# Linear attention, first half of a head: two output tiles behind the next block product, turned values ahead of it

## The chip, the cores and the metric

One core of a Trainium2 chip runs the whole program. The metric is the device time of one execution in microseconds, from the first to the last instruction with what lies around them; smaller is better. In the tables and rows PE is TensorE's matmul unit, PEld its weight loads, DVE VectorE, ACT ScalarE, POOL GpSimd, SP the engine that issues most DMAs.

## What is computed

Two post-norm transformer layers over 1024 tokens (two sequences of 512) of width 512. The first has softmax attention and a feed-forward layer whose weights come from a codebook; the second has linear attention with decay and a feed-forward layer with integer weights. The change touches the linear attention alone. For each of its 32 heads, cut to what matters:

```python
qkv = silu(x @ qkv_w.T)                    # per head: q, k, v, each [2, 512, 128]
step over blocks of 32 tokens:
    scores = (q_blk @ k_blk.T) * diag_decay
    intra  = scores @ v_blk
    inter  = (q_blk * q_decay) @ kv
    kv     = kv * block_decay + (k_blk * k_decay).T @ v_blk
    out    = intra + inter
attn   = all heads side by side            # [2, 512, 32 * 128]
normed = norm_w * attn * rsqrt(mean(attn ** 2) + 1e-5)
gate   = sigmoid(x @ gate_w.T)
result = (gate * normed) @ out_w.T         # [2, 512, 512]
```

The kernel computes a head's output as one product of a 512 x 512 lower triangle of decayed scores with the values, for each of the two sequences, instead of the scan over blocks.

## The kernel before, in words

Everything in this stage is float32 made of two parts: a rounded "high" part (ScalarE writes it) and the rest, a "low" part (a subtraction on VectorE, or on GpSimd for weights). Each product is then three matmuls, high x high, high x low and low x high (`three`, lines 401 to 403).

**Heads.** `body(h)` is written out for each engine and runs for h = 0, 1, in a loop for 2 to 30, and for 31 and 32. A body makes the projections of head h and at the same time the attention of head a = h - 1 and the last output tiles of head a - 1. The order on each engine is by hand. The engines meet through counting semaphores alone: `e.wait_ge(c["o_added"], n)` holds an engine, and all that is behind it in its own order, until that count is reached.

**Projections.** The four projections of a head, for two sequences, are made in two groups g (keys and queries in the first half of the body, values and gate in the second) by seven block products `p1` to `p7`, each of six 512-column matmuls. `p1`, `p6`, `p7`, `p4` accumulate into one PSUM bank, `X_B`, in this order, and ScalarE copies the bank out between them (`copy(g, h, 0..2)`, line 1678): `p6`, `p7` and `p4` each wait for the copy of the product before (semaphore `copied`). `p5` and `p3` go to bank `Z_B`, `p2` to `Y2_B`; VectorE adds these banks to the copies (`add`, line 1858), and `p3` waits for the add that frees `Z_B`.

**Attention.** For a sequence b: `turn_values(a, b)` transposes the values by four 128-column matmuls with the identity (line 1518) into bank `V_B`; `values_high` (ACT, line 1692) and `values_low` (DVE, line 1866) split them. `scores(a, b, piece)` makes the score triangle in three pieces, of 512, 384 and 256 + 128 columns. VectorE multiplies each by the decays (`scores_scaled`, line 1879; piece 2 takes two instructions), ScalarE rounds it (`scores_high`, line 1701), and VectorE subtracts (`scores_low`, line 1886, both operands in SBUF). `values(a, b)` multiplies scores and values, 12 matmuls into bank `Y_B`. ScalarE squares it (line 1708), VectorE applies the gate (`gated`, line 1895), ScalarE rounds (`out_high`, line 1715) and VectorE subtracts (`out_low`, line 1899, both operands in SBUF).

**Output tiles.** `out_tile(a, b, i)` projects 128 tokens, three 512-column matmuls, into bank `O_B`. All tiles use that one bank, so tile i waits until VectorE has added tile i - 1 to the sum (`add_output`, line 1827, semaphore `o_added`):

```python
def out_tile(a, b, i, bank=O_B, ring=1):
    ...
    if late(o * 4 + i, ring):
        e.wait_ge(c["o_added"], o * 4 + i + 1 - ring)
```

**GpSimd** makes the sums of weight blocks (`weight_sums`, lines 2008 to 2012) and their low parts (`weights_low`, line 2017) for the next products, the decays (`decays`, line 2025, which waits until all eight scalings of the head before are done) and the running sum of squares (`square_sum`, line 2030). In the first half of a body its order is `weight_sums(1, h)`, `weights_low(1, h)`, `square_sum(a, 0)`, `decays(h)`, `weight_sums(0, h + 1)`.

**SP** issues the loads of weights, decays and output weights a head ahead.

Of the kernel before, what the change touches and what calls it, by code (L numbers as in the profile page):

```python
# [144 lines left out]
def build(nc, x, w_q, w_k, w_v, w_o, codebook, book_rows, idx, picked_idx, picked_rows, qkv_w, out_w, gate_w, norm_w,  # L145
          decay, wf_gate, wf_up, wf_down, scales, out, wdram, phases="ABCD"):
    ctx = ExitStack()
    with ctx:
# [1178 lines left out]
        if "C" in phases:  # L1327
# [118 lines left out]
            def c_tensor(e):  # L1446
# [123 lines left out]
                def body(h):  # L1570
                    units, attend, old = not is_int(h, HEADS), late(h, 1), late(h, 2)
                    a = h - 1
                    if not units:
                        tail(a)
                        return
                    if attend:
                        turn_values(a, 0)
                    p1(0, h)
                    if old:
                        out_tile(a - 1, 1, 0)  # L1580
                    p2(0, h)
                    if is_int(h, 0):
                        turn_sums(0, 4)
                    if attend:
                        scores(a, 1, 0)
                        scores(a, 1, 1)
                        values(a, 0)
                    p5(0, h)
                    if old:
                        out_tile(a - 1, 1, 1)  # L1590
                    if is_int(h, 0):
                        turn_sums(4, 8)
                    p6(0, h)
                    if is_int(h, 0):
                        turn_sums(8, 10)
                    if attend:
                        scores(a, 1, 2)
                    if old:
                        out_tile(a - 1, 1, 2)
                    p7(0, h)  # L1600
                    if attend:
                        turn_values(a, 1)
                    if old:
                        out_tile(a - 1, 1, 3)
                    p4(0, h)
                    p3(0, h)

                    if attend:
                        values(a, 1)
                    p1(1, h)  # L1610
                    if attend:
                        out_tile(a, 0, 0)
                    p2(1, h)
                    scores(h, 0, 0)
                    scores(h, 0, 1)
                    p5(1, h)
                    if attend:
                        out_tile(a, 0, 1)
                    p6(1, h)
                    scores(h, 0, 2)  # L1620
                    if attend:
                        out_tile(a, 0, 2)
                    p7(1, h)
                    if attend:
                        out_tile(a, 0, 3)
                    p4(1, h)
                    p3(1, h)
# [46 lines left out]
            def c_scalar(e):  # L1674
# [54 lines left out]
                def body(h):  # L1729
                    units, attend = not is_int(h, HEADS), late(h, 1)  # L1730
                    a = h - 1
                    if attend:
                        values_high(a, 0)
                    if units:
                        if attend:
                            e.wait_ge(c["part_ready"], h * 4)
                        if is_int(h, 0):
                            weights_high(e, 0, 0, 2)
                        copy(0, h, 0, kq[:, K0, :])
                        if is_int(h, 0):  # L1740
                            sums_high(0, 8)
                        weights_high(e, 1, h, 0)
                        weights_high(e, 1, h, 1)
                        e.wait_ge(c["summed"], h * 6 + 1)
                        nonlinear(ACT.Silu, kq[:, K0, :])
                        part_high(h, 0, 1, k_h[:, 0, :], kq[:, K0, :])
                        weights_high(e, 1, h, 2)
                    if attend:
                        squares(a, 0)
                        scores_high(a, 1, 0)  # L1750
                        scores_high(a, 1, 1)
                        out_high(a, 0)
                    if units:
                        copy(0, h, 1, kq[:, K1, :])
                        if is_int(h, 0):
                            sums_high(8, 10)
                    if attend:
                        scores_high(a, 1, 2)
                    if units:
                        copy(0, h, 2, kq[:, Q1, :])  # L1760
                    if attend:
                        values_high(a, 1)
                    if units:
                        e.wait_ge(c["x_made"], h * 8 + 4)
                        nonlinear(ACT.Silu, kq[:, Q0, :], banks[X_B][:])
                        part_high(h, 1, 2, q_h[:, 0, :], kq[:, Q0, :])
                        e.wait_ge(c["summed"], h * 6 + 2)
                        nonlinear(ACT.Silu, kq[:, Q1, :])
                        if attend:
                            e.wait_ge(c["s_made"], a * 6 + 6)  # L1770
                        part_high(h, 2, 3, q_h[:, 1, :], kq[:, Q1, :])
                    if attend:
                        o_high(a)
                    if units:
                        e.wait_ge(c["summed"], h * 6 + 3)
                        nonlinear(ACT.Silu, kq[:, K1, :])
                        part_high(h, 3, 4, k_h[:, 1, :], kq[:, K1, :])

                    if attend:
                        squares(a, 1)  # L1780
                    if units:
                        if attend:
                            e.wait_ge(c["v_turned"], a * 2 + 2)
                        copy(1, h, 0, cv_whole[:, 0, :])
                    if attend:
                        out_high(a, 1)
                    if units:
                        if not is_int(h, HEADS - 1):
                            weights_high(e, 0, h + 1, 0)
                            weights_high(e, 0, h + 1, 1)  # L1790
                        e.wait_ge(c["summed"], h * 6 + 4)
                        nonlinear(ACT.Silu, cv_whole[:, 0, :])
                        scores_high(h, 0, 0)
                        scores_high(h, 0, 1)
                        if not is_int(h, HEADS - 1):
                            weights_high(e, 0, h + 1, 2)
                        copy(1, h, 1, cv_whole[:, 1, :])
                        scores_high(h, 0, 2)
                        if attend:
                            e.wait_ge(c["y_done"], a * 2 + 2)  # L1800
                        copy(1, h, 2, gate_f[:, 1, :])
                        e.activation(sigmoid_of_eps, eps[:], ACT.Sigmoid)
                        e.wait_ge(c["summed"], h * 6 + 5)
                        nonlinear(ACT.Sigmoid, gate_f[:, 1, :])
                        e.wait_ge(c["x_made"], h * 8 + 8)
                        nonlinear(ACT.Sigmoid, gate_f[:, 0, :], banks[X_B][:])
                        e.wait_ge(c["summed"], h * 6 + 6)
                        nonlinear(ACT.Silu, cv_whole[:, 1, :])
# [20 lines left out]
            def c_vector(e):  # L1829
# [77 lines left out]
                def body(h):  # L1907
# [18 lines left out]
                    if attend:  # L1926
                        gated(a, 0)
                        scores_low(a, 1, 0)
                        scores_low(a, 1, 1)
                    if old and units:  # L1930
                        add_output(e, a - 1, 1, 1, O_B)
                    if attend:
                        out_low(a, 0)
                        scores_scaled(a, 1, 2)
                    if old and units:
                        add_output(e, a - 1, 1, 2, O_B)
                    if attend:
                        scores_low(a, 1, 2)
                    if units:
                        add(kq[:, Q1, :], Z_B, h * 6 + 3, "z_made", h * 4 + 1)  # L1940
                        if old:
                            add_output(e, a - 1, 1, 3, O_B)
                    if attend:
                        values_low(a, 1)
                    if units:
                        low(h, 1, q_l[:, 0, :], kq[:, Q0, :], q_h[:, 0, :])
                        low(h, 2, q_l[:, 1, :], kq[:, Q1, :], q_h[:, 1, :])
                    else:
                        for i in range(1, CHUNKS):
                            add_output(e, a - 1, 1, i, TAIL_O[i])  # L1950
# [205 lines left out]
```

## Time and profile before

| | |
|---|---|
| median of 3 runs | 3028.25 us (3017.39 to 3029.55) |
| the profiled execution | 3028.52 us, span 3026.7 us |
| TensorE (matmul) busy | 2885.0 us, 95% of the span |
| TensorE weight loads busy | 2504.5 us, 83% |
| VectorE busy | 2119.3 us, 70% |
| GpSimd busy | 1854.5 us, 61% |
| ScalarE busy | 1373.4 us, 45% |
| TensorE's mean granted clock | 0.981 |

The span runs from the first to the last instruction of the profiled execution, and its time is 1.8 us more. A matmul's record is longer than the slot it takes, because matmuls are pipelined: the distance from one start to the next is what counts. The linear attention lies between about 1705 and 2800 us of the span.

### The profile page before, as it was taken

What the parts mean: (1) busy time and instruction counts of PE and PEld (TensorE: products, weight loads), DVE (VectorE), ACT (ScalarE), POOL (GpSimd) and SP (SyncE); (2) the same over time, 40 slices, a digit from 0 to 9 for tenths busy, and PEclk for the clock granted to TensorE, in tenths of its full rate; (3) what the DMA queues carried; (4) which work ended last, traced back from release to release, by engine and by line L of the source; (5) the groups of instructions that cost most, each with busy time, mean ns of one, the idle gap of its engine ahead of it and who ended that gap; (6) DMA issues with size and microseconds to landing.
All of it is one profiled execution on the core that took longest, in us unless ns stands there. A gap on an engine that the chain in (4) does not pass through costs nothing.

```text
span 3026.7 us, 61541 instructions
## 1 busy us (share of the span) xinstructions
PE 2885.0 (95%) x21852; PEld 2504.5 (83%) x21852; DVE 2119.3 (70%) x4128; ACT 1373.4 (45%) x2543; POOL 1854.5 (61%) x1798
## 2 busy tenths in 40 slices
PE   7999999999799999999999899999999999999898
PEld 6888888888599998989997688888888888887786
DVE  4676666766667777767776677777777777777656
ACT  3444444544322222222221566666676666666322
POOL 7777777777777777777772555555555555553000
PEclk9999999999899999999999899999999999999899
DMA  3121111110133333322321111111111111110111
GB/s 97 39 45 24 23 44 38 44 17 10 42 97 91 87 84 87 86 81 80 89 74 40 42 49 42 48 45 45 42 49 42 49 45 45 43 47 18 53 52 36
DMA packets 173494, 159.61 MB, mean 53 GB/s; under 512 B 53168, under 2 KB 137264, under 8 KB 173328
## 3 DMA queue, kind: packets, MB, share of 16 engines
q1 hardware_dynamic: 117552, 91.06, 10.1%
q10 hardware_dynamic: 15552, 56.63, 5.4%
q0 software_dynamic: 40224, 9.60, 4.0%
q8 instruction: 117, 1.92, 0.3%
q14 instruction: 49, 0.40, 0.0%
HBM read 150.50 MB, written 6.68 MB: 52 GB/s over the span
## 4 chain that ended last, share of the span: by engine, by line
PE 86%; DVE 9%; issue 2%; ACT 2%; DMA 0%; DVEq 0%; SPq 0%; ACTq 0%
PE bank L401 22%; PE bank L403 21%; PE bank L402 21%; PE bank L970 18%; PE bank L562 2%; DVE rounded_c L1886 2%; DVE bf_code L1226 1%; DVE acc L1145 1%; PE bank L1518 1%; DVE plain_c L1895 1%; DVE plain_c L1827 1%; ACT plain_c L1708 1%; DVE stats L246 1%; PE bank L319 1%; DVE plain_code L1236 0%
## 5 line engine op out<-in xcount | busy, mean ns | idle before, releaser
L789 POOL DMA_INDIRECT gathered_rows<-in_codebook_dram,codes_at x1232 | 1221.1, 991 | 377.0 <-issue 375.2
L970 PEld LDWEIGHTS bank<-bf_code 128*128 128x128 bf16 x10560 | 594.0, 98 | 23.8 <-issue 20.0
L970 PE MATMUL bank<-bf_code 128*128 128x128 bf16 x10560 | 602.8, 220 | 10.5 <-DVE bf_code L1226 10.5
L401 PE MATMUL bank<-rounded_c 128*128 128x512 f32 (+3 forms) x1152 | 422.4, 367 | 41.3 <-DVE plain_c L1827 32.1
L2017 POOL TENSOR_TENSOR rounded_c<-plain_c,rounded_c 128x512 fp32r<-128x512 f32 (+2 forms) x192 | 293.0, 1539 | 236.1 <-ACT rounded_c L1666 236.1
L403 PE MATMUL bank<-rounded_c 128*128 128x512 f32 (+3 forms) x1152 | 417.1, 362 | 0.0
L402 PE MATMUL bank<-rounded_c 128*128 128x512 f32 (+3 forms) x1152 | 416.9, 362 | 0.0
L401 PEld LDWEIGHTS bank<-rounded_c 128*128 128x128 f32 x1152 | 218.0, 189 | 93.6 <-DVE plain_c L1827 36.4
L401 PE MATMUL bank<-rounded_a 128*128 128x512 f32 (+3 forms) x768 | 275.8, 359 | 10.8 <-DVE rounded_a L733 8.3
L1097 ACT ACTIVATE fp_code<-plain_code,row_shift 128x1024 f16<-128x1024 int32 x110 | 126.1, 1147 | 349.3 <-DVE bf_code L1226 280.9
L402 PE MATMUL bank<-rounded_a 128*128 128x512 f32 (+3 forms) x768 | 268.4, 349 | 0.0
L403 PE MATMUL bank<-rounded_a 128*128 128x512 f32 (+3 forms) x768 | 268.3, 349 | 0.0
L402 PEld LDWEIGHTS bank<-rounded_c 128*128 128x128 f32 x1152 | 218.2, 189 | 32.7
L403 PEld LDWEIGHTS bank<-rounded_c 128*128 128x128 f32 x1152 | 218.2, 189 | 32.7
L1236 DVE TENSOR_TENSOR plain_code<-bank,plain_code 128x512 f32<-128x512 f32 x220 | 150.8, 686 | 130.8 <-PE bank L970 129.1
L2030 POOL TENSOR_TENSOR plain_c<-plain_c 128x512 f32<-128x512 f32 x64 | 97.3, 1521 | 205.4 <-ACT plain_c L1708 205.4
L401 PE MATMUL bank<-x_hi,rounded_c 128*128 128x512 f32 x512 | 208.5, 407 | 3.3 <-POOL rounded_c L2017 1.8
L1886 DVE TENSOR_TENSOR rounded_c<-plain_c,rounded_c 128x384 fp32r<-128x384 f32 (+1 forms) x192 | 202.9, 1083 | 2.0 <-ACT rounded_c L1701 2.0
L1858 DVE TENSOR_TENSOR plain_c<-plain_c,bank 128x512 f32<-128x512 f32 x192 | 131.4, 685 | 101.9 <-PE bank L403 80.7
L403 PE MATMUL bank<-x_hi,rounded_c 128*128 128x512 f32 x512 | 201.7, 394 | 0.0
L402 PE MATMUL bank<-x_lo,rounded_c 128*128 128x512 f32 x512 | 201.1, 393 | 0.0
L1226 DVE TENSOR_SCALAR bf_code<-fp_code,row_number 128x1024 bf16<-128x1024 f16 x440 | 188.4, 489 | 0.0
(158 smaller groups left out, 5884.8 us busy)
## 6 DMA issues: line engine op xcount, KB each, us to landing
plain_code<-in_picked_rows_dram ACTq DMA_DIRECT2D x108, 512.0 KB
plain_c<-in_qkv_w_dram SPq DMA_DIRECT2D x96, 256.0 KB, 3.0
gathered_rows<-in_codebook_dram,codes_at POOLq DMA_INDIRECT x1232
plain_a<-in_w_q_dram SPq DMA_DIRECT2D x8, 1024.0 KB, 5.4
plain_a<-in_w_o_dram SPq DMA_DIRECT2D x8, 1024.0 KB, 5.5
plain_c<-in_gate_w_dram SPq DMA_DIRECT2D x32, 256.0 KB, 3.1
plain_c<-in_decay_dram SPq DMA_DIRECT2D x32, 256.0 KB, 2.6
plain_c<-in_out_w_dram SPq DMA_DIRECT2D x32, 256.0 KB, 2.5
```

The costliest lines, as they stand in the source:

```text
L401: e.matmul(out_ap, l_hi, r_hi, start=start, stop=False, skip_group_check=read_between)
L402: e.matmul(out_ap, l_hi, r_lo, start=False, stop=False, skip_group_check=read_between)
L403: return e.matmul(out_ap, l_lo, r_hi, start=False, stop=stop, skip_group_check=read_between)
L789: e.indirect_dma_start(gathered_rows[0:m, t % 2, k, c * CODE:(c + 1) * CODE], None, codebook, bass.IndirectOffsetOnAxis(ap=codes_at[0:m, t ...
L970: op = e.matmul(banks[G_BANK + q % PICK_RING][:, g * P:(g + 1) * P], row_hot[:, q // 2 % 2, b, at:at + P], part[:, b, :], start=(b == 0 an ...
L1097: e.activation(spread[:, p % 2, :], row_codes[:, p % 2, :].bitcast(I32), ACT.Identity, bias=row_shift[:, 0:1], scale=1.0 / LO).then_inc(pi ...
L1226: op = e.tensor_scalar(row_hot[:, p % 2, b, :], spread[:, p % 2, :], row_number[:, b:b + 1], None, ALU.is_equal)
L1236: e.tensor_tensor(masked_f[:, q % 2, :].rearrange("p (g k l) -> p g k l", g=ROUND, k=CODE), banks[G_BANK + q % PICK_RING][:].rearrange("p ...
L1858: e.tensor_tensor(dst, dst, banks[bank][:], ALU.add).then_inc(c["summed"], 1)
L1886: e.tensor_tensor(s_l[:, at:at + w], s_f[:, at:at + w], s_h[:, at:at + w].bitcast(F32), ALU.subtract).then_inc(c["s_ready"], 1)
L2017: e.tensor_tensor(cw_lo[g][:, blocks, :, :].rearrange("p w c n -> p (w c n)"), src(g), cw_hi[g][:, blocks, :, :].rearrange("p w c n -> p ( ...
L2030: e.tensor_tensor(sum_sq[:, b, :], sum_sq[:, b, :], square, ALU.add).then_inc(c["sq_done"], 1)
```

## The change

Three orders change, in the first half of `body(h)`.

- TensorE: `turn_values(a, 1)` moves from behind `p7` to ahead of it. `out_tile(a - 1, 1, 2)` moves from ahead of `p7` to behind it, and `out_tile(a - 1, 1, 3)` from ahead of `p4` to behind it.
- ScalarE: `values_high(a, 1)` moves ahead of the copy of `p7` (`copy(0, h, 2)`).
- VectorE: `scores_scaled(a, 1, 2)` moves ahead of `add_output` of tile 1, and `scores_low(a, 1, 2)` ahead of `out_low(a, 0)` and `add_output` of tile 2. `values_low(a, 1)` moves ahead of `add_output` of tile 3.

No operation is added or removed, and GpSimd's and SP's orders stay.

```diff
@@ TensorE, body(h)
                     if attend:
                         scores(a, 1, 2)
+                        turn_values(a, 1)
+                    p7(0, h)
                     if old:
                         out_tile(a - 1, 1, 2)
-                    p7(0, h)
-                    if attend:
-                        turn_values(a, 1)
+                    p4(0, h)
                     if old:
                         out_tile(a - 1, 1, 3)
-                    p4(0, h)
                     p3(0, h)
@@ ScalarE, body(h)
                     if attend:
                         scores_high(a, 1, 2)
+                        values_high(a, 1)
                     if units:
                         copy(0, h, 2, kq[:, Q1, :])
-                    if attend:
-                        values_high(a, 1)
@@ VectorE, body(h)
                         scores_low(a, 1, 1)
+                        scores_scaled(a, 1, 2)
                     if old and units:
                         add_output(e, a - 1, 1, 1, O_B)
                     if attend:
+                        scores_low(a, 1, 2)
                         out_low(a, 0)
-                        scores_scaled(a, 1, 2)
                     if old and units:
                         add_output(e, a - 1, 1, 2, O_B)
-                    if attend:
-                        scores_low(a, 1, 2)
                     if units:
                         add(kq[:, Q1, :], Z_B, h * 6 + 3, "z_made", h * 4 + 1)
+                    if attend:
+                        values_low(a, 1)
+                    if units:
                         if old:
                             add_output(e, a - 1, 1, 3, O_B)
-                    if attend:
-                        values_low(a, 1)
```

## Rows read from the trace of the kernel before

**Rows 1.** The page, the chain that ended last, shares by engine

```profile
PE 86%; DVE 9%; issue 2%; ACT 2%; DMA 0%; DVEq 0%; SPq 0%; ACTq 0%
```

**Rows 2.** Windows view, one stretch: PE, PEld, DVE, ACT, POOL busy, clock, DMA

```profile
1740.00:2770.00 1030.00, 997.58 (x4857) 834.59 (x4857) 759.12 (x1155) 699.98 (x1184) 575.54 (x503) 1.00 0.16 44
```

**Rows 3.** Waits of TensorE and its weight loads: total us, times, longest

```profile
PE bank L401 <- DVE plain_c L1827: 32.1, 30, 1.1
...
PEld bank L401 <- ACT plain_c L1678: 14.6, 32, 1.5
```

**Rows 4.** Timeline of TensorE, one head's first half: start us, us

```profile
2208.78 0.28 PE L402 MATMUL bank<-rounded_c 128*128 128x128 f32 x1
...
2208.89 0.27 PE L403 MATMUL bank<-rounded_c 128*128 128x128 f32 x1
...
2210.24 0.50 PE L401 MATMUL bank<-rounded_c 128*128 128x512 f32 x1 [1.07 <-DVE plain_c L1827]
...
2211.03 0.39 PE L401 MATMUL bank<-rounded_c 128*128 128x512 f32 x1
...
2212.40 0.60 PE L1518 MATMUL bank<-identity,plain_c 128*128 128x128 f32 x4
...
2212.75 0.48 PE L401 MATMUL bank<-rounded_c 128*128 128x512 f32 x1
...
2213.07 0.39 PE L402 MATMUL bank<-rounded_c 128*128 128x512 f32 x1
...
2216.27 0.39 PE L401 MATMUL bank<-rounded_c 128*128 128x512 f32 x1
```

**Rows 5.** Timeline of TensorE, the same head's second half

```profile
2228.76 0.40 PE L403 MATMUL bank<-rounded_c 128*128 128x512 f32 x1
...
2229.85 0.50 PE L401 MATMUL bank<-rounded_c 128*128 128x512 f32 x1
```

**Rows 6.** Timeline of VectorE, the same head; first line by a narrower window

```profile
2206.51 1.52 DVE L1886 TENSOR_TENSOR rounded_c<-plain_c,rounded_c 128x512 fp32r<-128x512 f32 x1
...
2206.51 3.07 DVE L1886 TENSOR_TENSOR rounded_c<-plain_c,rounded_c 128x512 fp32r<-128x512 f32 x2
2209.51 0.67 DVE L1827 TENSOR_TENSOR plain_c<-plain_c,bank 128x512 f32<-128x512 f32 x1
2210.11 0.68 DVE L1899 TENSOR_TENSOR rounded_c<-plain_c,rounded_c 128x512 fp32r<-128x512 f32 x1
2210.71 0.61 DVE L1879 TENSOR_TENSOR plain_c<-bank,plain_c 128x256 f32<-128x256 f32 x2
2211.91 0.94 DVE L1886 TENSOR_TENSOR rounded_c<-plain_c,rounded_c 128x384 fp32r<-128x384 f32 x1
...
2227.07 0.62 DVE L1879 TENSOR_TENSOR plain_c<-bank,plain_c 128x256 f32<-128x256 f32 x2 [0.18 <-PE bank L403]
```

**Rows 7.** Timeline of GpSimd, the same head; last line by a narrower window

```profile
2205.07 2.40 POOL L2017 TENSOR_TENSOR rounded_c<-plain_c,rounded_c 128x1024 fp32r<-128x1024 f32 x1 [1.92 <-ACT rounded_c L1666]
2207.43 1.74 POOL L2030 TENSOR_TENSOR plain_c<-plain_c 128x512 f32<-128x512 f32 x1
2211.39 1.04 POOL L2025 TENSOR_TENSOR plain_c<-plain_c 128x512 f32<-128x512 f32 x1 [2.23 <-DVE plain_c L1879]
...
2212.39 1.05 POOL L2008 TENSOR_TENSOR plain_c<-plain_c 128x256 f32<-128x256 f32 x1
```

**Rows 8.** Timeline of ScalarE, the same head

```profile
2208.57 0.60 ACT L1678 ACTIVATE plain_c<-bank 128x512 f32<-128x512 f32 x1 [1.23 <-PE bank L403]
2211.35 0.53 ACT L1701 ACTIVATE rounded_c<-plain_c 128x384 fp32r<-128x384 f32 x1 [2.19 <-DVE plain_c L1879]
2212.59 0.60 ACT L1678 ACTIVATE plain_c<-bank 128x512 f32<-128x512 f32 x1 [0.72 <-PE bank L403]
2213.09 0.59 ACT L1692 ACTIVATE rounded_c<-bank 128x512 fp32r<-128x512 f32 x1
```

**Rows 9.** One line's durations in ns, min/median/max, 1740 to 2770 us

```profile
L1827 DVE TENSOR_TENSOR plain_c<-plain_c,bank x237: 673/680/689, 1741.0 to 2767.6; 128x512 f32<-128x512 f32 x119
```

More of the change, by code:

```diff
@@ L1932, in body @@
                     if attend:
+                        scores_low(a, 1, 2)
                         out_low(a, 0)
-                        scores_scaled(a, 1, 2)
                     if old and units:
                         add_output(e, a - 1, 1, 2, O_B)
-                    if attend:
-                        scores_low(a, 1, 2)
                     if units:
                         add(kq[:, Q1, :], Z_B, h * 6 + 3, "z_made", h * 4 + 1)
-                        if old:
-                            add_output(e, a - 1, 1, 3, O_B)
                     if attend:
@@ L1945, in body @@
                     if units:
+                        if old:
+                            add_output(e, a - 1, 1, 3, O_B)
                         low(h, 1, q_l[:, 0, :], kq[:, Q0, :], q_h[:, 0, :])
```

## The prediction

> **What bounds the kernel now.** First the page: the chain that ended last lies on TensorE for 86% of the span [rows 1], so a time is gained or lost where TensorE waits. Then the windows view of the linear attention's steady part: of 1030 us TensorE is busy 997.6, VectorE 759, ScalarE 700, GpSimd 576, at a granted clock of 1.00 [rows 2]. No other engine is near full, and what can be won there by better order is about the 32.4 us that TensorE stands idle. The waits view says which wait that is: 32.1 us in 30 pieces of at most 1.1 us, all on VectorE's line 1827, `add_output` [rows 3]. One head's timeline shows the place. The third score piece's last product starts at 2208.89; the next product, the first of `out_tile(a-1, 1, 2)`, starts at 2210.24 [rows 4]. It needs the projection bank, which `add_output` of tile 1 frees at 2209.51 + 0.67 = 2210.18; TensorE follows 0.06 later [rows 4, 6]. VectorE reaches that add only after two score subtractions of 1.52 us and, by 2206.51 + 3.07, to 2209.58 [rows 6].
>
> That head repeats: 30 waits with one greatest length are 30 heads, numbers 2 to 31. So I work out one head and multiply by 30.
>
> **What the change removes.** A 128-column product takes a slot of 2208.89 - 2208.78 = 0.11, so that, free of the wait, TensorE would go on at 2209.00 instead of 2210.24: 1.24. The first product after the wait takes 0.10 more than its slot: the output tile lasts 2211.03 - 2210.24 = 0.79, against 0.69 for three products at the rate of a block product, (2212.40 - 2211.03)/6 = 0.23 [rows 4]. Together 1.34 per head.
>
> **What TensorE does in the new order.** From 2209.00:
> - `turn_values` takes 2212.75 - 2212.40 = 0.35 and the product behind it 0.32 instead of 0.23 [rows 4]. Its data are long ready. `p7` so starts at 2209.35. It needs ScalarE's copy of `p6`, over at 2208.57 + 0.60 = 2209.17 [rows 8]: the turn, moved here, covers that copy. `p7`'s last product starts at 2210.59, its slot ends at 2210.82.
> - `out_tile` 2 needs `add_output` of tile 1. VectorE now does the two scalings of the third piece ahead of it, at 2209.51; they last 0.61, to 2210.12, and an add ends 0.60 behind the operation before it (2210.18 against 2209.58) [rows 6]: 2210.72. TensorE could start at 2210.78 and is free at 2210.82. The old wait is gone, by 0.04 only; the tile ends at 2211.51.
> - `p4` needs the copy of `p7`, which had the turn and a tile (0.35 + 0.69) as cover, and now has one tile. The second half of the head already has this very order, and there the weight loads wait on the copy, 14.6 us in 32 pieces [rows 3]: `p4` starts 2229.85 - 2228.76 = 1.09 after `p7`'s last product [rows 5]. So 2210.59 + 1.09 = 2211.68. ScalarE has one thing more in front of the copy, `values_high`: the score rounding of the third piece can start at 2210.15 (0.035 behind the scaling, as now) and takes 0.53, `values_high` 0.59, and each starts about 0.1 before the one before it ends (2213.09 against 2212.59 + 0.60) [rows 8]. That puts the copy at 2211.08 or so instead of 2211.02; I add 0.07: `p4` at 2211.75. New wait: 0.24, and 0.10 for its first product. Its slot ends at 2211.75 + 1.47 = 2213.23.
> - `out_tile` 3 needs `add_output` of tile 2, and that is the term which decides. VectorE now has `scores_low` of the third piece and `out_low` in front of it.
>
> **The price of those two subtractions.** Both read two SBUF operands, and so do GpSimd's operations beside them. The rows show that such pairs do not run together. The subtraction that starts at 2206.51 ends 0.55 after GpSimd's 2205.07 + 2.40 = 2207.47; GpSimd's next, begun 2207.43, lasts 1.74 and not 1.04 as another of its size; and the second subtraction, queued while it waited, ends at 2209.58, 0.41 after GpSimd's 2209.17. At 2211.91 one is held until 2212.43, ends 0.42 later, and GpSimd's next (begun 2212.39) ends 0.59 behind that [rows 6, 7]. They take turns, whole instruction by whole instruction. Adds that read PSUM are free of it: 673 to 689 ns throughout [rows 9].
>
> In the new order the scalings end at 2210.12. `decays` on GpSimd follows 0.08 later as now, 2210.20 to 2211.23. `scores_low` has its operand at 2210.71, so it is behind, and ends at 2211.23 + 0.42 = 2211.65. GpSimd's first weight sum has been waiting since 2211.19, and `out_low` queues at 2211.57: by the turns above GpSimd is next, to 2212.24 (0.59), then `out_low`, to 2212.80 (0.55). `add_output` of tile 2 ends 0.60 later, 2213.40, and `out_tile` 3 starts at 2213.45 in place of 2213.23: 0.22, and 0.10 for its first product. Bounds: if `out_low` is not held, it takes its 0.60 slot and this wait is nothing; if GpSimd puts one more operation in front, it is 0.59 more. I take one turn, because the pair of rows at 2207.43 is the same situation.
>
> The Trainium skill, "SBUF — State Buffer", section "Who interferes with whom", states the same as a rule: a VectorE instruction with two SBUF inputs and a GpSimd instruction that reads SBUF exclude each other for a whole instruction, and issue order decides who blocks. It speaks against this change, since it puts `out_low` beside GpSimd's weight sums, and the trace agrees (the 1.52 and 0.94 us subtractions). By it the sum below comes to 3008.7 us, without it to 2998.8.
>
> **The sum.** `out_tile` 3 at 2213.45 takes 0.79, `p3` 1.37; `values(a, 1)` starts at 2215.61 where it now starts at 2216.27 [rows 4]. `p3`'s own need, the Q1 add, lies 0.6 behind `add_output` of tile 2, at 2214.0, ahead of `p3`'s 2214.24. So 1.34 removed, 0.34 and 0.32 given back, 0.66 to 0.68 left. I keep 0.66.
>
> The second half runs as before, 0.66 earlier. ScalarE and VectorE come out of the first half about 1.7 earlier, which only adds slack; `out_low(a, 1)` may then meet GpSimd's rounding and be held some 0.2, which the 0.18 that VectorE stands waiting for TensorE at 2227.07 takes up [rows 6]. No DMA is moved past another: the decay and output-weight loads on SP's queue are released about a microsecond earlier, for a use a head later. Heads 0, 1 and 32 lack the old tiles and change by tenths.
>
> 30 x 0.66 = 19.8 us. From the profiled execution's 3028.5 us (span 3026.7), which lies on the median of 3028.25, that gives **3008.7 us**.
>
> **Rivals.**
> - *VectorE keeps its turn*: `out_low` follows `scores_low` without GpSimd between. Then only the 0.34 at `p4` is given back: 30 x 0.99 = 29.7, 2998.8 us. Against it: 2207.43.
> - *One GpSimd operation more gets ahead* of `out_low`: 0.59 later, 0.07 left per head, 3026.4 us: no change. For it, GpSimd queues its next before the last ends (2212.39 against 2212.43) [rows 7]; against it, in just that place the waiting subtraction went first.
> - *Slower*: GpSimd's weight sums, four in a row, all go ahead of `out_low`. Three more of 0.59 are 1.77; 0.66 - 1.77 = -1.11, times 30: 3061.8 us. It decides as soon as `out_low` ends later than 2213.46, 0.66 behind my place for it. Nothing in the trace shows two GpSimd operations passing a waiting subtraction.
> - *The wait is not removed*: were the scalings to last 0.1 longer, `out_tile` 2 would wait a little again; each tenth there moves `p4` only beyond the 0.24 that it waits anyway. It stays inside the first case.
>
> **Numbers.** My case 0.67, VectorE keeps its turn 0.13, one more operation ahead or a like loss 0.13, slower 0.07. My case alone is 3008.7 with 3004 to 3013: ±0.1 us per head on the copy and the turns is ±3, and executions differ by as much again. Two in ten are left out if the range goes from 2997, which takes in the second case, to 3017. Faster or slower than 0.5% (15 us, about what a measurement of this kernel can tell from no change) means below 3013 or above 3043. Most of my case (0.58) and all of the second lie below 3013: faster 0.70; same 0.09 + 0.13 and a little of the last, 0.23; slower 0.07.
>
> **What would show it.** In the new profile: no wait of 1.1 at `out_tile` 2; `p4` of the first half 1.09 to 1.2 behind `p7`'s last product; `out_low` some 1.2 us long instead of 0.68, with the first weight sum of GpSimd ending 0.55 ahead of its end; `out_tile` 3 waiting 0.1 to 0.3 on line 1827; head period shorter by 0.66. A plain `out_low` of 0.7 would mean the second case; one of 1.8 or more, the third or worse. The prediction is also wrong if the second half gains a wait that it lacks now.

## The result, and the profile after

The changed kernel takes 3030.64 us (median of 18 runs, 3024.04 to 3042.07) against 3022.83 us before (18 runs, 3017.39 to 3030.41). The ratio is 1.0025, with an interval of 1.0014 to 1.0035: a quarter of a per cent slower, where I had forecast 0.65% faster. The profiled execution has 3037.10 us, with a span of 3035.3.

The page's chain that ended last, shares by engine, VectorE's up from 9% to 13%; answers to [rows 1]:

```profile
PE 78%; DVE 13%; issue 6%; ACT 2%; DMA 0%; DVEq 0%; SPq 0%; ACTq 0%
```

The windows view of the linear attention's steady part, with the columns of [rows 2]:

```profile
1740.00:2770.00 1030.00, 997.09 (x4806) 817.88 (x4805) 802.73 (x1141) 691.85 (x1174) 606.07 (x500) 1.00 0.16 44
```

The waits of TensorE there; answers to [rows 3]:

```profile
PE bank L401 <- DVE plain_c L1825: 30.6, 29, 1.1
```

TensorE is as busy as before (997.1 us against 997.6) and again loses some 30 us to `add_output` (now line 1825). VectorE is busy 803 us instead of 759 and GpSimd 606 instead of 576, though neither has an operation more. The wait was not removed but put elsewhere, and something makes two engines' instructions longer (an instruction that is held counts as busy).

**One head, TensorE's timeline** (start, duration, line, operation); answers to [rows 4, 5]:

```profile
2212.82 0.28 PE L403 MATMUL bank<-rounded_c 128*128 128x128 f32 x1
...
2214.54 0.39 PE L403 MATMUL bank<-rounded_c 128*128 128x512 f32 x1
...
2214.77 0.42 PE L401 MATMUL bank<-rounded_c 128*128 128x512 f32 x1
...
2215.63 0.50 PE L401 MATMUL bank<-rounded_c 128*128 128x512 f32 x1
...
2216.89 0.40 PE L403 MATMUL bank<-rounded_c 128*128 128x512 f32 x1
...
2217.37 0.50 PE L401 MATMUL bank<-rounded_c 128*128 128x512 f32 x1
...
2219.54 0.39 PE L401 MATMUL bank<-rounded_c 128*128 128x512 f32 x1
...
2233.49 0.50 PE L401 MATMUL bank<-rounded_c 128*128 128x512 f32 x1 [1.06 <-DVE plain_c L1825]
...
2237.03 0.60 PE L1518 MATMUL bank<-identity,plain_c 128*128 128x128 f32 x4
```

The first half did what was predicted. `turn_values` follows the third score piece at once (not shown in a row), `out_tile` 2 starts at 2214.77 right behind `p7`'s last product, `p4` 1.09 behind it (2215.63 - 2214.54), and `out_tile` 3 at 2217.37, 0.48 behind `p4`'s last product where 0.23 is free running. From the third piece's last product to `values(a, 1)` it is 2219.54 - 2212.82 = 6.72 us, and it was 2216.27 - 2208.89 = 7.38 [rows 4]: 0.66 won, the predicted figure.

The loss is in the second half: `out_tile(a, 0, 3)` starts at 2233.49, after a wait of 1.06. From `values(a, 1)` to the next head it is 2237.03 - 2219.54 = 17.49, and it was 2232.70 - 2216.27 = 16.43 (the row of 2232.70 is below): 1.06 lost. Not shown in rows: a head takes 35.15 us instead of 34.77, medians over the heads.

**VectorE and GpSimd in the first half**; answers to [rows 6, 7]. VectorE:

```profile
2214.64 0.94 DVE L1884 TENSOR_TENSOR rounded_c<-plain_c,rounded_c 128x384 fp32r<-128x384 f32 x1
...
2215.50 1.22 DVE L1897 TENSOR_TENSOR rounded_c<-plain_c,rounded_c 128x512 fp32r<-128x512 f32 x1
...
2216.65 0.67 DVE L1825 TENSOR_TENSOR plain_c<-plain_c,bank 128x512 f32<-128x512 f32 x1
```

GpSimd:

```profile
2214.13 1.04 POOL L2022 TENSOR_TENSOR plain_c<-plain_c 128x512 f32<-128x512 f32 x1 [1.03 <-DVE plain_c L1877]
...
2215.12 2.20 POOL L2005 TENSOR_TENSOR plain_c<-plain_c 128x256 f32<-128x256 f32 x2
```

`out_low` (line 1897) is held as predicted, 1.22 us for 0.68, with GpSimd's first weight sum between it and `scores_low`, and the add of tile 2 behind it ends at 2217.32, 0.05 ahead of `out_tile` 3.

**The second half.** VectorE after (the 0.69 us line is by a narrower window that holds only the first of the two):

```profile
2226.27 1.15 DVE L1877 TENSOR_TENSOR plain_c<-bank,plain_c 128x512 f32<-128x512 f32 x2
...
2228.34 0.69 DVE L1825 TENSOR_TENSOR plain_c<-plain_c,bank 128x512 f32<-128x512 f32 x1 [0.93 <-PE bank L403]
...
2228.95 0.69 DVE L1884 TENSOR_TENSOR rounded_c<-plain_c,rounded_c 128x512 fp32r<-128x512 f32 x1
...
2228.95 3.36 DVE L1884 TENSOR_TENSOR rounded_c<-plain_c,rounded_c 128x512 fp32r<-128x512 f32 x2
```

GpSimd after, the subtraction for 1024 columns of the next head's weights:

```profile
2229.06 2.83 POOL L2014 TENSOR_TENSOR rounded_c<-plain_c,rounded_c 128x1024 fp32r<-128x1024 f32 x1 [0.84 <-ACT rounded_c L1665]
```

The same place before, VectorE and GpSimd:

```profile
2225.07 0.69 DVE L1827 TENSOR_TENSOR plain_c<-plain_c,bank 128x512 f32<-128x512 f32 x1
...
2225.67 1.22 DVE L1886 TENSOR_TENSOR rounded_c<-plain_c,rounded_c 128x512 fp32r<-128x512 f32 x2
```

```profile
2226.71 2.44 POOL L2017 TENSOR_TENSOR rounded_c<-plain_c,rounded_c 128x1024 fp32r<-128x1024 f32 x1 [0.84 <-ACT rounded_c L1666]
```

The two score subtractions take 3.36 us where they took 1.22. VectorE is done with its scalings at 2227.42 and then stands (waits, with all that is behind it in its order) 0.93 us in front of the add of output tile 1, until TensorE has made that tile. The subtractions, queued behind the add, start at 2228.95. GpSimd's long subtraction starts at 2229.06. The first gets through in 0.69, GpSimd is next until 2231.89, and the second subtraction ends 0.42 behind it, at 2232.31. The scalings of the third piece and the add of tile 2 follow, and TensorE goes on with tile 3 at 2233.49. GpSimd's start hangs on VectorE's scalings, by way of ScalarE's roundings of the scores and then of the weights; the pair's start hangs on TensorE. Before, VectorE reached that add late and did not stand there, the pair started at 2225.67 and was done by 2226.89, and GpSimd came at 2226.71. Counted from the start of `values(a, 1)`, the pair starts where it did (2228.95 - 2219.54 = 9.41, before 2225.67 - 2216.27 = 9.40), and GpSimd 0.92 sooner (9.52 for 10.44).

### The profile page after: what moved, and what is told of

It is laid out like the page before. It is cut to its first block, busy times and chain, and to the rows that moved or that the text cites. A ratio compares the mean times of both kernels' runs of the same rounds, so it can differ in the third digit from the quotient of the medians.

```text
span 3035.3 us, 61541 instructions
## 1 busy us (share of the span) xinstructions
PE 2890.9 (95%) x21852; PEld 2493.4 (82%) x21852; DVE 2173.5 (72%) x4128; ACT 1370.8 (45%) x2543; POOL 1895.3 (62%) x1798
## 4 chain that ended last, share of the span: by engine, by line
PE 78%; DVE 13%; issue 6%; ACT 2%; DMA 0%; DVEq 0%; SPq 0%; ACTq 0%
PE bank L401 19%; PE bank L403 18%; PE bank L402 18%; PE bank L970 18%; DVE rounded_c L1884 3%; PE bank L562 2%; DVE plain_c L1825 2%; DVE bf_code L1226 1%; DVE plain_c L1877 1%; DVE acc L1145 1%; DVE plain_c L1893 1%; ACT plain_c L1707 1%; DVE stats L246 1%; DVE plain_code L1236 0%; PE bank L1518 0%
## 5 line engine op out<-in xcount | busy, mean ns | idle before, releaser
L2014 POOL TENSOR_TENSOR rounded_c<-plain_c,rounded_c 128x512 fp32r<-128x512 f32 (+2 forms) x192 | 308.3, 1619 | 273.6 <-ACT rounded_c L1665 273.6
L1884 DVE TENSOR_TENSOR rounded_c<-plain_c,rounded_c 128x384 fp32r<-128x384 f32 (+1 forms) x192 | 248.2, 1319 | 2.0 <-ACT rounded_c L1700 2.0
L1856 DVE TENSOR_TENSOR plain_c<-plain_c,bank 128x512 f32<-128x512 f32 x192 | 131.1, 683 | 90.4 <-PE bank L403 86.7
L1825 DVE TENSOR_TENSOR plain_c<-plain_c,bank 128x512 f32<-128x512 f32 x256 | 172.8, 676 | 28.1 <-PE bank L403 27.8
```

The source lines that it names most:

```text
L1825: e.tensor_tensor(proj[:, t, :], proj[:, t, :], banks[bank][:], ALU.add).then_inc(c["o_added"], 1)
L1856: e.tensor_tensor(dst, dst, banks[bank][:], ALU.add).then_inc(c["summed"], 1)
L1884: e.tensor_tensor(s_l[:, at:at + w], s_f[:, at:at + w], s_h[:, at:at + w].bitcast(F32), ALU.subtract).then_inc(c["s_ready"], 1)
L2014: e.tensor_tensor(cw_lo[g][:, blocks, :, :].rearrange("p w c n -> p (w c n)"), src(g), cw_hi[g][:, blocks, :, :].rearrange("p w c n -> p ( ...
```

## The experiments

The theory after this reading: the second half is slow because the pair of score subtractions and GpSimd's long subtraction, which take turns, now meet; and they meet because VectorE and ScalarE arrive early while the pair itself is kept back by an add that waits for TensorE. Its rivals: VectorE's stand of 0.93 us is the cause by itself; TensorE's or VectorE's new order slows the second half in some other way.

"Head" is the distance from one head's first `turn_values` to the next head's in the timeline of TensorE, a median over the heads. Each ratio is to runs of the kernel before that were made together with that kernel's (their medians lie between 3022.8 and 3024.4 us).

| kernel | median us | ratio to before, interval | head, us |
|---|---|---|---|
| the change | 3030.64 | 1.0025 (1.0014 to 1.0035) | 35.15 |
| pair first | 3002.79 | 0.9925 (0.9906 to 0.9945) | 34.10 |
| rounding held | 3003.71 | 0.9932 (0.9911 to 0.9953) | 34.09 |
| rounding short | 3002.32 | 0.9922 (0.9894 to 0.9950) | 34.09 |
| scaling twice | 2999.17 | 0.9923 (0.9893 to 0.9954) | 34.10 |
| VectorE as before | 3065.93 | 1.0136 (1.0118 to 1.0154) | 36.43 |
| VectorE's order alone | 3047.86 | 1.0076 (1.0049 to 1.0103) | 35.50 |
| pair first on before | 3045.51 | 1.0070 (1.0046 to 1.0094) | 35.49 |
| pair first, `out_low` later | 3003.14 | 0.9925 (0.9898 to 0.9951) | 34.16 |
| pair first, `out_low` behind Q1 | 2991.66 | 0.9897 (0.9877 to 0.9917) | 33.75 |

**Pair first.**

```diff
-                    if attend:
-                        add_output(e, a, 0, 1, bank(1))
                     if units:
                         scores_low(h, 0, 0)
                         scores_low(h, 0, 1)
+                    if attend:
+                        add_output(e, a, 0, 1, bank(1))
+                    if units:
                         scores_scaled(h, 0, 2)
```

> The changed kernel with VectorE's add_output(a, 0, 1) moved behind scores_low(h, 0, 0) and scores_low(h, 0, 1). Theory (turn-taking): in the changed kernel VectorE stands 0.93 us for output tile 1 in front of these two subtractions, so that they start at the same moment as GpSimd's 2.4 us rounding of the next weights and take 3.36 us instead of 1.22. Out of the add's shadow they run ahead of GpSimd in about 1.2 us, the wait of 1.06 at output tile 3 goes, and the head takes 34.1 us (35.15 in the changed kernel, 34.77 before): some 20 us less than before, about 3002. Rival (the stand of 0.93 itself makes VectorE late): the same direction, but only 0.9 back, 34.2. Rival (TensorE's order in the second half is at fault): stays at 35.1.

VectorE in the second half of one head:

```profile
2250.73 1.58 DVE L1884 TENSOR_TENSOR rounded_c<-plain_c,rounded_c 128x512 fp32r<-128x512 f32 x2 [0.23 <-ACT rounded_c L1700]
```

The pair takes 1.58, where 1.2 was expected: not shown in a row, its first subtraction lasts 1.11, held by GpSimd's shorter subtraction before the long one, and the second is under way when the long one comes at 2252.14. The head is 34.10 and the time 3002.8, as expected. The rival with TensorE's order falls; that of the stand does not yet, since the stand went too.

**Rounding held.** GpSimd waits until the pair is done; VectorE's order stays.

```diff
-                def weights_low(g, h):
+                def weights_low(g, h, scores_done=None):
                     for piece, (blocks, src) in enumerate(W_PIECES):
                         e.wait_ge(cw_hi_done[g], h * 3 + piece + 1)
+                        if piece == 2 and scores_done is not None:
+                            e.wait_ge(c["s_ready"], scores_done)
...
-                        weights_low(0, h + 1)
+                        weights_low(0, h + 1, h * 6 + 2)
```

> The changed kernel with one wait more: GpSimd holds the third rounding subtraction of the next head's key and query weights until the two score subtractions of this half are done. VectorE's order, with the add in front, stays. Theory (turn-taking): the pair takes 1.2 us instead of 3.36 although VectorE still stands 0.9 us for output tile 1; the wait at output tile 3 goes and the head takes 34.1 us, about 3002 in all. Rival (VectorE's stand of 0.93 is the cause): stand and wait both stay, head 35.1, time as the changed kernel.

VectorE, then GpSimd:

```profile
2247.50 0.69 DVE L1825 TENSOR_TENSOR plain_c<-plain_c,bank 128x512 f32<-128x512 f32 x1 [0.92 <-PE bank L403]
...
2248.11 1.16 DVE L1884 TENSOR_TENSOR rounded_c<-plain_c,rounded_c 128x512 fp32r<-128x512 f32 x2
```

```profile
2249.34 2.40 POOL L2016 TENSOR_TENSOR rounded_c<-plain_c,rounded_c 128x1024 fp32r<-128x1024 f32 x1 [1.97 <-DVE rounded_c L1884]
```

The stand of 0.92 is still there, the pair takes 1.16, GpSimd goes behind it, and the head is 34.09. So the stand itself costs TensorE nothing; the meeting does. Not shown in rows: in these two runs and in the next two, `values(a, 1)` to the next head is 16.44 us, which is what it was before the change (16.43).

**Rounding short.**

```diff
+                        part, rest = src(g), blocks
+                        if short and piece == 2:
+                            rest = slice(WS1, WS1 + 1)
+                            part = cw_sum[:, 0, :]
...
-                        weights_low(0, h + 1)
+                        weights_low(0, h + 1, True)
```

> The changed kernel in which that third rounding subtraction covers 256 of its 1024 columns in heads 1 to 31; the low parts of the other columns stay those of head 0, so part of the weights' low half is left out. Theory (turn-taking): GpSimd holds VectorE for 0.7 instead of 2.4 us, the pair takes about 1.7 us, the wait at output tile 3 goes, head 34.1 us, about 3002. Rival (VectorE's stand for tile 1): head stays at 35.1.

VectorE, then GpSimd:

```profile
2251.11 1.70 DVE L1884 TENSOR_TENSOR rounded_c<-plain_c,rounded_c 128x512 fp32r<-128x512 f32 x2
```

```profile
2251.23 1.16 POOL L2018 TENSOR_TENSOR rounded_c<-plain_c,rounded_c 128x256 fp32r<-128x256 f32 x1 [0.84 <-ACT rounded_c L1665]
```

The two still meet, GpSimd 0.12 behind the pair's start, but the hold is shorter: 1.70 for the pair, as expected. The second subtraction again ends 0.42 behind GpSimd's (2252.81 and 2252.39). VectorE has time for a hold of this length: the head is 34.09. So the price of the meeting hangs on how long GpSimd's instruction is.

**Scaling twice.**

```diff
                     for j, col in blocks:
                         n = SEQ - j * P
+                        if not b and piece == 0:
+                            e.tensor_tensor(s_l[:, 0:n], banks[S_BANKS[piece]][:, col:col + n],
+                                            dec[:, 0:n], ALU.mult)
```

> The changed kernel in which VectorE does the 512-column scaling of the second half's first score piece twice, the first time into a buffer that is overwritten later: 0.6 us of work added to each head, nothing left out. Theory (the loss is a meeting of two engines that came early): VectorE's stand for output tile 1 shrinks from 0.93 to 0.33, the rounding on ScalarE and so GpSimd's subtraction come 0.6 later, the score pair starts at the same moment as before, now well ahead of GpSimd, and takes 1.2 us; the wait at tile 3 goes: head 34.1, about 3002, faster for more work. Rival (VectorE is simply too full in the second half): the added 0.6 goes onto the wait, head 35.2 to 35.7, 3032 or more.

VectorE, then GpSimd:

```profile
2242.98 0.69 DVE L1878 TENSOR_TENSOR rounded_c<-bank,plain_c 128x512 fp32r<-128x512 f32 x1
...
2245.05 0.69 DVE L1825 TENSOR_TENSOR plain_c<-plain_c,bank 128x512 f32<-128x512 f32 x1 [0.33 <-PE bank L403]
...
2245.66 1.16 DVE L1887 TENSOR_TENSOR rounded_c<-plain_c,rounded_c 128x512 fp32r<-128x512 f32 x2
```

```profile
2246.37 2.71 POOL L2017 TENSOR_TENSOR rounded_c<-plain_c,rounded_c 128x1024 fp32r<-128x1024 f32 x1 [1.45 <-ACT rounded_c L1665]
```

With the added scaling (2242.98, 0.69) VectorE stands 0.33, the pair starts at 2245.66 and is done at 2246.82, and GpSimd, 0.6 later with ScalarE, begins at 2246.37, 0.71 behind the pair's start instead of 0.11, so that the second subtraction is under way first. The kernel is 31 us faster than the change by the medians, for more work. VectorE was not too full in this half; it was early.

**Which part makes it early: VectorE as before.** The changed kernel with the third hunk of the diff taken back.

```diff
                         scores_low(a, 1, 1)
-                        scores_scaled(a, 1, 2)
                     if old and units:
                         add_output(e, a - 1, 1, 1, O_B)
                     if attend:
-                        scores_low(a, 1, 2)
                         out_low(a, 0)
+                        scores_scaled(a, 1, 2)
...
```

> The changed orders of TensorE and ScalarE with VectorE's order as before. Theory: the third piece's scalings then end at 2211.3 in the clock of the head shown before, the score rounding and the turned values' rounding stand in front of the copy of p7, and p4 waits 1.4 us instead of 0.35: first half about 0.2 us longer than before. VectorE and ScalarE come out of it no earlier, so that the second half's score pair is 1.2 us and there is no wait at output tile 3. Head 34.9 to 35.1, time 3027 to 3034. Rival (the second half's wait comes from TensorE's order): wait at tile 3 there too, head 36 or more, over 3055.

TensorE's timeline of one head, its two long waits:

```profile
2236.71 0.50 PE L401 MATMUL bank<-rounded_c 128*128 128x512 f32 x1 [1.22 <-ACT plain_c L1677]
...
2254.65 0.50 PE L401 MATMUL bank<-rounded_c 128*128 128x512 f32 x1 [1.05 <-DVE plain_c L1825]
```

The wait of `p4` came, 1.22 where 1.4 was expected, though the first half lost about 0.5 and not 0.2 (not shown in a row). But the second half's wait at tile 3 is there too, 1.05 us, in 23 of 30 heads. That was the rival's outcome, and I had thought that the wait needed VectorE's order. It comes with TensorE's and ScalarE's new orders, which this run has together; neither was run alone.

Of the seven heads without it, one is the last, which has no next weights. The other six are an experiment of their own. One of them, VectorE (`out_low(a, 1)`, the pair) and GpSimd (the first two subtractions for the next weights, then the long one):

```profile
2066.73 1.80 DVE L1897 TENSOR_TENSOR rounded_c<-plain_c,rounded_c 128x512 fp32r<-128x512 f32 x1
...
2070.12 1.15 DVE L1884 TENSOR_TENSOR rounded_c<-plain_c,rounded_c 128x512 fp32r<-128x512 f32 x2
```

```profile
2066.69 2.44 POOL L2015 TENSOR_TENSOR rounded_c<-plain_c,rounded_c 128x512 fp32r<-128x512 f32 x2 [0.79 <-ACT rounded_c L1665]
...
2071.24 2.41 POOL L2015 TENSOR_TENSOR rounded_c<-plain_c,rounded_c 128x1024 fp32r<-128x1024 f32 x1 [2.11 <-ACT rounded_c L1665]
```

And the head of the waits above, where the wait is there:

```profile
2246.82 0.69 DVE L1897 TENSOR_TENSOR rounded_c<-plain_c,rounded_c 128x512 fp32r<-128x512 f32 x1
...
2250.10 3.36 DVE L1884 TENSOR_TENSOR rounded_c<-plain_c,rounded_c 128x512 fp32r<-128x512 f32 x2
```

```profile
2246.84 2.53 POOL L2015 TENSOR_TENSOR rounded_c<-plain_c,rounded_c 128x512 fp32r<-128x512 f32 x2 [0.80 <-ACT rounded_c L1665]
```

In the first of these heads GpSimd starts 0.04 ahead of `out_low(a, 1)`, in the second 0.02 behind it (over the heads: 0.01 to 0.04 ahead in the six, from 0.01 ahead to 0.03 behind in the 23). Where GpSimd is first, `out_low` is held and takes 1.80 instead of 0.69. VectorE then comes to its scalings and to the add about 1.2 us later and does not stand there; GpSimd's long subtraction, which hangs on those scalings, comes later too, 1.12 behind the pair's start (2071.24 and 2070.12). The pair takes 1.15 instead of 3.36, and the head is 1.0 us shorter (35.43 against 36.42, not shown in rows). One hold that makes VectorE late saves the costlier one.

**VectorE's order alone**, on the kernel before: the third hunk of the diff and nothing else.

> The kernel before with VectorE's new order alone, TensorE's and ScalarE's as before. Theory: output tile 2, still ahead of p7, waits 0.6 longer for its add, which now stands behind the scalings, head 35.3 to 35.5. p4 still ends late, one tile nearer to the second values product, so VectorE and ScalarE reach the second half as late as in the kernel before: no wait at the second half's output tile 3, and the score pair there 1.2 us. Rival (VectorE's own reorder makes it early there): the wait at tile 3 appears, head 36.4.

TensorE's only long wait in a head, and VectorE's pair in the second half:

```profile
2254.70 0.50 PE L401 MATMUL bank<-rounded_c 128*128 128x512 f32 x1 [1.60 <-DVE plain_c L1827]
```

```profile
2270.34 1.21 DVE L1886 TENSOR_TENSOR rounded_c<-plain_c,rounded_c 128x512 fp32r<-128x512 f32 x2
```

As expected: tile 2 waits 1.60 instead of 1.07, the pair takes 1.21, and tile 3 does not wait. With the run before it, this says that VectorE's new order is not what brings VectorE and ScalarE early. By the rows it is TensorE, which makes `p4` earlier against `values(a, 1)`. After the change `out_tile` 3 stands between `p4` and `p3`; from `p4`'s last product to `values(a, 1)` it is 2219.54 - 2216.89 = 2.65 us, and before it was 2216.27 - 2214.68 = 1.59. The queries and keys, for which ScalarE and VectorE wait on `p4`, come 1.06 earlier in the clock of the second half. Not shown in rows: that distance is 2.6 to 2.7 us in the run with VectorE's old order as well, and 1.60 in this one. The rows of before (the second is the next head's `turn_values`):

```profile
2214.68 0.39 PE L403 MATMUL bank<-rounded_c 128*128 128x512 f32 x1
...
2232.70 0.60 PE L1518 MATMUL bank<-identity,plain_c 128*128 128x128 f32 x4
```

**Pair first on the kernel before.** The same edit as in the first experiment.

> The kernel before the change with only the reorder that mended the changed kernel: add_output(a, 0, 1) behind the two score subtractions. Theory: in the kernel before VectorE reaches that add late and does not stand there, and the pair already takes 1.2 us, so there is nothing to win; the add now ends at about 2227.4 in the clock of the head shown before, while TensorE wants tile 2 at 2226.86: a new wait of 0.6, head 35.3 to 35.5, some 15 to 20 us slower than before. Rival (the reorder is good by itself, whatever the first half does): faster than before, head 34.5 or less.

TensorE's waits in one head:

```profile
2250.93 0.50 PE L401 MATMUL bank<-rounded_c 128*128 128x512 f32 x1 [1.07 <-DVE plain_c L1827]
...
2268.25 0.50 PE L401 MATMUL bank<-rounded_c 128*128 128x512 f32 x1 [0.50 <-DVE plain_c L1827]
```

The old wait of 1.07 stays and a new one of 0.50, near the 0.6 expected, stands at tile 2 of the second half; the kernel is 21 us slower than before. The order that mends the changed kernel harms the kernel before: there the add was due first.

**The wait left at the first half's tile 3.** On top of the pair first, `out_low` behind the add of tile 2:

```diff
                         scores_low(a, 1, 2)
-                        out_low(a, 0)
                     if old and units:
                         add_output(e, a - 1, 1, 2, O_B)
+                    if attend:
+                        out_low(a, 0)
                     if units:
                         add(kq[:, Q1, :], Z_B, h * 6 + 3, "z_made", h * 4 + 1)
```

> The kernel with the score pair first (head 34.10 us), and in the first half VectorE's out_low(a, 0) moved behind add_output of tile 2. Theory (turn-taking also makes the wait at the first half's output tile 3): add_output of tile 2 then ends 0.6 behind scores_low, 1.15 us earlier, the wait of 0.25 and the 0.10 behind it go, and the head takes 33.75 to 33.8 us, 10 us less than with the pair first alone, about 2992. Rival (tile 3 waits for something else, the copy or tile 2's product): head stays at 34.1.

VectorE (`out_low`, add of Q1), then TensorE (`p3`):

```profile
2232.62 1.11 DVE L1897 TENSOR_TENSOR rounded_c<-plain_c,rounded_c 128x512 fp32r<-128x512 f32 x1
...
2233.66 0.68 DVE L1856 TENSOR_TENSOR plain_c<-plain_c,bank 128x512 f32<-128x512 f32 x1
```

```profile
2234.39 0.50 PE L401 MATMUL bank<-x_hi,rounded_c 128*128 128x512 f32 x1
```

A miss: head 34.16. Tile 3 no longer waits, but `out_low` is still held (1.11 us), now in front of the Q1 add, for which `p3` waits (it starts 0.05 behind that add's end). One more step moves `out_low` behind the Q1 add too:

```diff
-                        out_low(a, 0)
                     if units:
                         add(kq[:, Q1, :], Z_B, h * 6 + 3, "z_made", h * 4 + 1)
+                    if attend:
+                        out_low(a, 0)
```

> The score pair first, and out_low(a, 0) behind add_output of tile 2 and behind the add of the second queries (Q1). In the run with out_low between these two the wait of tile 3 was gone, but p3 waited instead for the Q1 add, which now stood behind a held out_low. Theory (turn-taking, and whatever TensorE needs next must not stand behind a held subtraction): neither tile 3 nor p3 waits, head 33.8 us, 0.3 less than with the pair first alone, about 2992. Rival (another wait follows at values(a, 1), which needs values_low behind out_low, or at p3 still): head 34.0 to 34.2, 3001.

VectorE (add of Q1, `out_low`), and the windows view with the columns of [rows 2]:

```profile
2229.90 0.68 DVE L1856 TENSOR_TENSOR plain_c<-plain_c,bank 128x512 f32<-128x512 f32 x1
...
2230.50 1.22 DVE L1897 TENSOR_TENSOR rounded_c<-plain_c,rounded_c 128x512 fp32r<-128x512 f32 x1
```

```profile
1740.00:2770.00 1030.00, 1026.60 (x4990) 852.37 (x4991) 782.71 (x1190) 716.75 (x1212) 586.98 (x503) 1.00 0.16 45
```

Nothing TensorE needs soon stands behind the held `out_low`: head 33.75, 2991.7 us, ratio 0.9897. This version beats both kernels. TensorE is busy 1026.6 of 1030 us, so that little idle time is left to win by order in this stage.

## Why the prediction was wrong

Right, with their sizes: the old wait goes; `p4` waits for its copy, 1.09 behind `p7` (I had 1.16; the turned values' rounding in front of the copy cost nothing); GpSimd takes its turn in front of `out_low`, which lasts 1.22; `out_tile` 3 waits 0.25 (I had 0.22); the first half wins 0.66 (I had 0.66). The rivals that I priced all concerned the first half, and none came.

The step that failed is the sentence "The second half runs as before, 0.66 earlier. ScalarE and VectorE come out of the first half about 1.7 earlier, which only adds slack". The number was right: 1.7 less 0.66 is 1.04, close to the 1.06 by which `p4` comes earlier. The conclusion was not. I had looked for a meeting at `out_low(a, 1)` alone (after the change VectorE gets in first there, at 2225.67 against GpSimd's 2225.78; not shown in rows), and not asked what the early engines would trigger. Early ScalarE releases GpSimd's long subtraction 0.92 us sooner; early VectorE gains nothing, since its next instruction waits for TensorE; so the starts of the pair behind that instruction and of GpSimd's subtraction, 1.04 us apart before (2225.67 and 2226.71), came to 0.11 (2228.95 and 2229.06). That is a loss of 1.06 per head against a gain of 0.66: 0.40 by this head, 0.38 by the medians, 11 us over the 29 heads that have both old tiles and next weights to make. The last head wins 1.0, so 10 are left; the profiled executions differ by 8.6 and the medians by 7.8.

The last head shows the same without an edit of the kernel. It has no next weights, so GpSimd has no long subtraction there, and in the changed kernel as it is it takes 2798.07 - 2764.19 = 33.88 us, with the pair at its short time though VectorE stands in front of it as well (0.65). TensorE's `turn_values` of that head and the next, then VectorE's add of tile 1 and the pair:

```profile
2764.19 0.60 PE L1518 MATMUL bank<-identity,plain_c 128*128 128x128 f32 x4
...
2798.07 0.60 PE L1518 MATMUL bank<-identity,plain_c 128*128 128x128 f32 x4
```

```profile
2790.36 0.69 DVE L1825 TENSOR_TENSOR plain_c<-plain_c,bank 128x512 f32<-128x512 f32 x1 [0.65 <-PE bank L403]
...
2790.96 1.15 DVE L1884 TENSOR_TENSOR rounded_c<-plain_c,rounded_c 128x512 fp32r<-128x512 f32 x2
```

The prediction named the case in its last line ("if the second half gains a wait that it lacks now") and gave it neither a mechanism nor a chance of its own. The rule that it cites from the Trainium skill, "SBUF — State Buffer", section "Who interferes with whom", that one of the two engines is locked out for a whole instruction of the other, fits this place too: the second subtraction ends 0.42 behind GpSimd's, as in [rows 6, 7]. It was applied to the instructions that the diff moves, and not to those that the diff makes meet.

## What to carry to other kernels

An engine that becomes early is not slack by itself: follow it to its next wait, see which instruction behind that wait stays where it was, and see what it has meanwhile released on another engine. Where two engines take turns on whole instructions, note the distance of their starts before a change (here 1.04 us; with the scaling done twice 0.71 was still enough, and 0.11 was not) as a margin, and ask of each moved wait whether it eats it. An operation that another engine needs soon should not stand in order behind one that can be held, nor one that can be held behind one that waits for a third engine; which order is right depends on who is early, and the same swap was worth -0.9% in one kernel and +0.7% in the other.

## What was not expected of the hardware

That one head could be 1.0 us shorter or longer by who of two engines comes first, within one execution (the run with VectorE's old order, 6 heads against 23): a start a few hundredths of a microsecond sooner or later decides. And that the hand-over between VectorE and GpSimd is regular to a hundredth: in the cases shown, a 384-column subtraction ends 0.41 to 0.42 us after GpSimd's instruction does.
